# A selective-scan layer: gate one slot earlier, matmuls and loads in another order

## The chip, the cores and the metric

One NeuronCore of a Trainium2 chip runs the whole program. The metric is the device time in microseconds from the start to the end of one execution; lower is better.

## The reference

Two residual layers on x of shape (4, 256, 128, 128), float32. Nearly all of the time goes to the second one, a Mamba block on 16 sequences (4 images times 4 groups of 64 channels) of 16384 positions:

```python
x = x + _L0_conv_ref(_gn(x), ...)
x = x + _L1_conv_ref(_gn(x), ...)
# _L1_conv_ref, per sequence:
xz = x @ W_in.T; xc, z = xz[..., :DI], xz[..., DI:]         # DI = 128
xc = silu(depthwise_conv(xc) + b_conv)
dt = softplus((xc @ W_xproj.T)[..., :RK] @ W_dt.T + b_dt)
h_t = exp(dt*A) * h_{t-1} + dt * B_t * xc                    # NS = 16 states per channel
y = sum_n h[n] * C[n] + xc * D_par
y = (y * silu(z)) @ W_outp.T
yn = gelu(layernorm(y) @ W_fc1.T + b_fc1) @ W_fc2.T + b_fc2  # the feed-forward part
out = silu(batchnorm(W_out @ (yn + skip_scale * x)))
```

## The kernel before

Stages A and B (statistics, first layer) take the first 1.7 ms. Stage C, which the change touches, works in 128 units of 512 positions. A unit has two halves (j = 0, 1: channels 0 to 127 and 128 to 255), a half has two chunks (c = 0, 1: two groups of 64 channels), and a chunk has 16 states. So a unit is 64 products q = 0 to 63, and every engine's program is written out as 64 **slots** per unit: `for j in range(2): for s in range(NQ)` with NQ = 32. Below, slot 20 of the second half is slot 52 of the unit.

For product q the work is: ScalarE makes the decay exp(dt*A) (L657, 6 slots ahead); VectorE makes the drive B*(dt*xc) into PSUM (L1114, one slot ahead) and runs the scan (L1123); GpSimd multiplies the state with C (L419, "product"), behind a small copy of the last state in odd slots (L413); TensorE adds the product to the bank Y with an identity matmul (L877, "sum"), 4 slots later. The first sum of a chunk has a matmul with the diagonal of D ahead of it (L874), which starts bank Y anew and so waits for the gate of the chunk before. Once per chunk VectorE makes dt*xc (L1100, "dt_x", both operands in SBUF) and later the gate Y*silu(z) (L1131), which waits for the 16th sum of its chunk.

B and C reach SBUF in rings of 8 rows, in loads of two rows (L301, 512 KB each, issued by SyncE): a load of B waits for the drives that free its place, a load of C for the products on GpSimd that free its place. All stand in one in-order queue, with the shifted copies of xn (L321) at slots 28 and 40.

Between those steps run the front of the next half (normalisation, projections L789, L807, L813, convolution L799, and the softplus, whose sums on GpSimd are L425, L433, L439) and the back of the last half: output projection, norm (GpSimd L448 makes yn), three feed-forward matmuls (L840), the last of them (L847), Gelu on ScalarE (L623 for the first half of the hidden units, L626 for the second), the second layer (L854, L858), and once per unit the last projection (L865) and its SiLU (L645). Tables of slot numbers (`F_...`, `B_...`, `U_...`) say in which slot each step is emitted, on every engine alike; on an engine the emitted order is the order of execution.

Of the kernel before, what the change touches and what calls it, by code (L numbers as in the profile page):

```python
# [13 lines left out]
P = 128  # L14
# [4 lines left out]
DM, DI, NS, KC, RK = 64, 128, 16, 4, 4  # L19
T = 512  # L20
NU = NB * HW // T
UPB = HW // T
NQ = 2 * NS
# [7 lines left out]
RING, RGRP = 8, 2  # L31
NGRP = RING // RGRP
DEEP = 8
LEAD_DRV, LEAD_EXP, LAG = 1, 6, 4
DBANKS, DU_BANK, Y_BANK, W_BANK, V_BANK = 3, 3, 4, 5, 7

F_Z, F_ZC, F_CONV, F_SILU, F_BC, F_BCC, F_DT, F_ABS, F_E, F_LN = 0, 1, 2, 7, 8, 9, 10, 11, 12, 14
F_X1, F_X2, F_DTS = 13, 17, 19
B_YZ, B_OUTP, B_YMC, B_YVAR, B_YRSTD, B_YN = LAG + 1, 9, 10, 11, 13, 15
B_FC1, B_GELU, B_FC1L, B_FC2, B_XI, B_XK = 18, 20, 21, 24, 26, 29  # L40
U_HAT, U_MEAN, U_SQ, U_VAR, U_RSTD, U_XG, U_XN, U_XN1 = 2, (3, 5), (4, 6), 7, 8, (11, 30), 13, 31
U_WOUT, U_FIN, U_RES = 29, 31, 3
S_LOADX, S_STORE, S_SHIFT = 0, 22, (28, 40)
# [2 lines left out]
def exists(u):  # L46
    return not isinstance(u, int) or 0 <= u < NU


def next_of(u, j):  # L50
    return (u, 1) if j == 0 else (u + 1, 0)


def last_of(u, j):
    return (u, 0) if j == 1 else (u - 1, 1)
# [15 lines left out]
def split_slot(slot):  # L71

    return slot // (2 * NQ), slot % (2 * NQ)


def build(nc, x, w_conv, gamma, beta, g_norm, b_norm, g_norm1, b_norm1, W_inT, W_cv, b_conv, W_xp, W_xpT, W_dtT,
          b_dt, A_log, D_par, W_outpT, skip, W_fc1T, b_fc1, W_fc2T, b_fc2, W_outT, bn_g, bn_b, bn_m, bn_v, out):
    with ExitStack() as ctx:
# [3 lines left out]
        def sem(name):  # L82
            return ctx.enter_context(nc.semaphore(name))
# [3 lines left out]
        bcd = nc.dram_tensor("bc_scratch", (2, 2, 2, NS, T), F32, kind="Internal").ap()  # L87
# [12 lines left out]
        brep, crep = [arena[:, k * RING * T:(k + 1) * RING * T].rearrange("p (r t) -> p r t", t=T) for k in range(2)]  # L100
# [115 lines left out]
        q_bload = [sem(f"q_B_loaded{i}") for i in range(NGRP)]  # L216
        q_cload = [sem(f"q_C_loaded{i}") for i in range(NGRP)]
        q_exp, q_drv, q_scan = sem("q_decay_ready"), sem("q_drive_ready"), sem("q_scanned")
        q_prod, q_sum, q_du = sem("q_product_ready"), sem("q_summed"), sem("q_du_ready")
# [26 lines left out]
        def _(sp):  # L246
# [41 lines left out]

            sp.wait_ge(s_c, 1)

            def load_bc(u, g):
                q = g * RGRP
                j, c, n = q // NQ, q // NS % 2, q % NS
                r = g % NGRP
                if q % NQ == 0:
                    sp.wait_ge(p_bcst, 16 * (2 * u + j + 1))
                    sp.sem_inc(q_turn, 1)
                for rep, loaded, used, w in ((brep, q_bload, q_drv, 0), (crep, q_cload, q_prod, 1)):
                    if not (isinstance(u, int) and u == 0 and q < RING):
                        sp.wait_ge(used, u * (2 * NQ) + (q - RING + RGRP))  # L300
                    sp.dma_start(rep[:, r * RGRP:(r + 1) * RGRP, :].rearrange("p r t -> p (r t)"),  # L301
                                 bcd[j, c, w, n:n + RGRP, :].rearrange("(a r) t -> a (r t)", a=1).to_broadcast(
                                     [P, RGRP * T])).then_inc(loaded[r], 16)

            def store_out(b, t, u):
                sp.wait_ge(u_res, u * 16 + 16)
                sp.dma_start(outv[bass.ds(b, 1), :, :, bass.ds(t * T, T)].rearrange("b p j t -> p b j t"),
                             fin[:, :, :].rearrange("p (a j) t -> p a j t", a=1)).then_inc(u_out, 16)
# [20 lines left out]
            whole = 2 * NQ // RGRP  # L329
            late = whole * 3 // 4  # L330

            def beside(u, g):

                slot = g * RGRP
                if exists(u + 1):
                    if slot == S_LOADX:
                        load_x(u + 1)
                    for j in range(NJ):
                        if slot == S_SHIFT[j]:
                            shift(u + 1, j)  # L340
                for j in range(2):
                    fu, fj = next_of(u, j)
                    if slot == j * NQ + S_STORE and exists(fu):
                        bc_store(fu, fj)

            def turn(b, t, v):
                for g in range(whole):
                    load_bc(v + 1, g)
                    beside(v + 1, g)
                    if g == late:  # L350
                        store_out(b, t, v)
# [3 lines left out]
            bc_store(0, 0)  # L355
            shift(0, 1)
            for g in range(whole):
                load_bc(0, g)
                beside(0, g)
            with sp.Fori(0, NB - 1) as b:  # L360
                with sp.Fori(0, UPB) as t:
                    turn(b, t, sp.snap(b * UPB + t))
            with sp.Fori(0, UPB - 2) as t:
                turn(NB - 1, t, sp.snap(t + (NB - 1) * UPB))
            turn(NB - 1, UPB - 2, NU - 2)
            store_out(NB - 1, UPB - 1, NU - 1)
            sp.wait_ge(u_out, 16 * (NU + 1))

# [338 lines left out]
        def _(pe):  # L707
# [35 lines left out]
            with pe.Fori(0, NB) as b:  # L743
                for j in range(NJ):
                    pe.wait_ge(s_diag, b * NJ + (j + 1))
                    for k in range(NP):
                        n = b * (NJ * NP) + (j * NP + k)
# [45 lines left out]
            def conv(u, j, c):  # L793
                s = 2 * u + j
                if c == 0:
                    pe.wait_ge(p_zc, s + 1)
                    pe.wait_ge(u_shift[j], 32 * (u + 1))
                for k in range(2):
                    ins = pe.matmul(W[c], wconv[:, c, k, :], xn[:, j, c, 2 * k + 1:2 * k + 1 + T],  # L799
                                    start=(k == 0), stop=(k == 1))  # L800
                if c == 1:
                    ins.then_inc(p_conv, 1)
# [66 lines left out]
            def total(u, q):  # L869

                n, c, j = q % NS, q // NS % 2, q // NQ
                if n == 0:
                    wait(pe, k_yz, (2 * u + j) * 2 + c)
                    pe.matmul(PS[:, Y_BANK, :], dgd[:, :], xc[:, j, c * T:(c + 1) * T], start=True, stop=False,  # L874
                              skip_group_check=True)
                pe.wait_ge(q_prod, u * (2 * NQ) + q + 1)
                pe.matmul(PS[:, Y_BANK, :], ident[:, :], prod[:, q % DEEP, :], start=False,  # L877
                          stop=(n == NS - 1), skip_group_check=True).then_inc(q_sum, 1)

            def emit(u):  # L880
                for j in range(2):
                    fu, fj = next_of(u, j)
                    bu, bj = last_of(u, j)
                    for s in range(NQ):
                        for q in range(s - LAG - 2, s - LAG + 1):

                            if q + max(0, 2 - q % NS) == s - LAG:
                                du, qq = split_slot(j * NQ + q)
                                if exists(u + du):
                                    total(u + du, qq)  # L890
                        if exists(fu):
                            for step, at in ((proj_z, F_Z), (proj_dt, F_DT), (proj_bc, F_BC)):
                                if s == at:
                                    step(fu, fj)
                            for c in range(2):
                                if s == F_CONV + c:
                                    conv(fu, fj, c)
                        if exists(bu):
                            for step, at in ((out_proj, B_OUTP), (y_var, B_YVAR), (fc1, B_FC1), (fc1_last, B_FC1L), (fc2, B_FC2)):
                                if s == at:  # L900
                                    step(bu, bj)
                        if j == 0:
                            for i in range(NJ):
                                if s == U_MEAN[i] and exists(u + 1):
                                    norm_centre(u + 1, i)
                            if s == U_VAR and exists(u + 1):
                                norm_var(u + 1)
                            if s == U_WOUT and exists(u - 1):
                                w_out(u - 1)
# [10 lines left out]
        def _(dve):  # L920
# [77 lines left out]
            for i in range(NI):  # L998
                v = w9[:, i * KK:(i + 1) * KK]
# [49 lines left out]
            with dve.Fori(0, NB) as b:  # L1049
# [6 lines left out]
                for j in range(NJ):  # L1056
# [6 lines left out]
                    for k in range(NP):  # L1063
                        n = b * (NJ * NP) + (j * NP + k)
# [68 lines left out]
            def emit(u):  # L1133
                for j in range(2):
                    bu, bj = last_of(u, j)
                    for s in range(NQ):
                        du, q = split_slot(j * NQ + s + LEAD_DRV)
                        if exists(u + du):
                            drive_q(u + du, q)
                        if exists(u):  # L1140
                            scan_q(u, j * NQ + s)
                        if s == B_YZ and exists(bu):
                            y_gate(bu, bj, 1)
                        if s == NS + B_YZ and exists(u):
                            y_gate(u, j, 0)

            emit(-1)
# [37 lines left out]
```

## Time and profile before

| | us |
|---|---|
| median of 3 runs | 17482.93 (17482.34 to 17488.95) |
| the profiled execution | 17497.52 |
| its span | 17496.0 |
| first scan of stage C | 1695.9 |
| last scan of stage C ends | 17458.7 |

The profile is of one execution. A page gives busy times over the whole span, groups by line, and the chain of work that ended last; the timeline gives single instructions with the idle time of the engine ahead of them in brackets and what ended it. The engines' instructions overlap by some 0.08 us in the trace: a scan of 1.27 us and a drive of 0.67 us together take 1.77 us.

### The profile page before, as it was taken

What the parts mean: (1) busy time and instruction counts of PE and PEld (TensorE: products, weight loads), DVE (VectorE), ACT (ScalarE), POOL (GpSimd) and SP (SyncE); (2) the same over time, 40 slices, a digit from 0 to 9 for tenths busy, and PEclk for the clock granted to TensorE, in tenths of its full rate; (3) what the DMA queues carried; (4) which work ended last, traced back from release to release, by engine and by line L of the source; (5) the groups of instructions that cost most, each with busy time, mean ns of one, the idle gap of its engine ahead of it and who ended that gap; (6) DMA issues with size and microseconds to landing.
All of it is one profiled execution on the core that took longest, in us unless ns stands there. A gap on an engine that the chain in (4) does not pass through costs nothing.

```text
span 17496.0 us, 198937 instructions
## 1 busy us (share of the span) xinstructions
PE 15152.8 (87%) x33842; PEld 5676.7 (32%) x33842; DVE 16748.0 (96%) x18597; ACT 12367.2 (71%) x16724; POOL 13684.8 (78%) x14673
## 2 busy tenths in 40 slices
PE   1776889999988989889888988899989998999888
PEld 0332333333333333333333333333333333333333
DVE  8887999999999999999999999999999999999999
ACT  0112777777777777777777777777777777777776
POOL 0001888888888888888888888888888888888887
PEclk9898888889888888998988899898898889888898
DMA  4333888888888888888888888888888888888887
GB/s 174 111 116 121 293 291 293 288 295 293 290 292 289 291 288 296 291 294 291 293 291 290 292 291 295 289 293 291 294 291 291 291 290 295 292 292 289 291 293 262
DMA packets 1353751, 4807.98 MB, mean 275 GB/s; under 512 B 157016, under 2 KB 157536, under 8 KB 1337312
## 3 DMA queue, kind: packets, MB, share of 16 engines
q1 hardware_dynamic: 1317856, 4673.21, 78.7%
q0 software_dynamic: 35840, 134.23, 3.0%
q14 instruction: 44, 0.36, 0.0%
q8 instruction: 11, 0.18, 0.0%
HBM read 4571.69 MB, written 167.77 MB: 271 GB/s over the span
## 4 chain that ended last, share of the span: by engine, by line
PE 26%; DVE 22%; issue 20%; POOL 16%; ACT 14%; DMA 1%; DVEq 1%; POOLq 0%; ACTq 0%; SPq 0%
POOL arena L419 13%; DVE arena L1123 12%; PE PS L877 12%; ACT arena L657 5%; DVE arena L1075 4%; PE PS L799 2%; PE PS L772 2%; PE PS L874 2%; DVE PS L1114 2%; ACT xn L559 1%; PE PS L847 1%; POOL rlu L425 1%; PE PS L854 1%; ACT vab L569 1%; PE PS L807 1%
## 5 line engine op out<-in xcount | busy, mean ns | idle before, releaser
L419 POOL TENSOR_TENSOR arena<-arena 128x512 f32<-128x512 f32 x8192 | 10550.8, 1292 | 1045.5 <-DVE arena L1123 996.6
L1123 DVE TENSOR_TENSOR_SCAN arena<-arena,init,PS 128x512 f32<-128x512 f32 x8192 | 10415.7, 1271 | 0.0
L877 PE MATMUL PS<-arena,ident 128*128 128x512 f32 x16384 | 8231.1, 639 | 3.5 <-POOL arena L419 3.2
L657 ACT ACTIVATE arena<-dt,aneg 128x512 f32<-128x512 f32 x8192 | 5457.4, 713 | 590.9 <-DVE arena L1123 568.5
L1114 DVE TENSOR_TENSOR PS<-arena,PS 128x512 f32<-128x512 f32 x8192 | 5547.0, 677 | 294.1 <-DMA arena<-bc_scratch 177.4
L877 PEld LDWEIGHTS PS<-arena,ident 128*128 128x128 f32 x16384 | 3216.7, 204 | 4877.0 <-issue 3771.0
L413 POOL TENSOR_TENSOR init<-arena,keepc 128x2 f32<-128x2 f32 x4096 | 777.8, 190 | 943.4 <-DVE arena L1123 941.9
L840 PE MATMUL PS<-yn,wfc 64*128 64x512 f32 x1536 | 759.2, 853 | 677.2 <-POOL yn L448 677.2
L393 POOL DMA_DIRECT2D x_scratch<-arena x64 | 48.4, 756 | 1587.5 <-DVEq L1079 1536.5
L753 PE MATMUL PS<-arena,dgw 128*128 128x512 f32 x2048 | 941.4, 620 | 322.4 <-DVE dgw L1061 177.7
L799 PE MATMUL PS<-xn,wconv 128*128 128x512 f32 x2048 | 990.1, 606 | 123.2 <-ACT vab L569 123.2
L632 ACT ACTIVATE xi<-PS 128x512 f32<-128x512 f32 x256 | 152.8, 597 | 1091.6 <-PE PS L858 1091.6
L847 PE MATMUL PS<-yn,wfc 64*128 64x512 f32 x512 | 530.1, 1137 | 453.4 <-ACT arena L623 452.6
L874 PE MATMUL PS<-xc,dgd 128*128 128x512 f32 x1024 | 804.2, 878 | 82.0 <-DVE yz L1131 79.2
L1075 DVE SCALAR_TENSOR_TENSOR arena<-arena,w 128x2048 f32<-128x2048 f32 x320 | 752.6, 2352 | 29.2 <-DVE arena L1068 16.6
L425 POOL TENSOR_TENSOR rlu<-rlu,vab 128x512 f32<-128x512 f32 x512 | 648.6, 1267 | 141.4 <-ACT vab L590 132.1
L514 ACT ACTIVATE arena<-arena,coef 128x2304 f32<-128x2304 f32 (+1 forms) x64 | 146.0, 2281 | 862.8 <-DVEq L1078 861.8
L626 ACT ACTIVATE arena<-PS,cols 128x512 f32<-128x512 f32 x512 | 323.6, 683 | 553.4 <-PE PS L847 553.4
L753 PEld LDWEIGHTS PS<-arena,dgw 128*128 128x128 f32 x2048 | 401.0, 198 | 862.2 <-issue 677.6
L433 POOL TENSOR_TENSOR rlu<-rlu,wlog 128x512 f32<-128x512 f32 x512 | 647.1, 1264 | 2.4 <-ACT wlog L600 2.4
L439 POOL TENSOR_TENSOR dt<-vab,rlu 128x512 f32<-128x512 f32 x512 | 647.3, 1264 | 0.0
L799 PEld LDWEIGHTS PS<-xn,wconv 128*128 128x128 f32 x2048 | 376.8, 192 | 692.2 <-issue 666.5
(159 smaller groups left out, 14419.4 us busy)
## 6 DMA issues: line engine op xcount, KB each, us to landing
arena<-bc_scratch SPq DMA_DIRECT2D x8192, 512.0 KB, 5.5
xn<-xn SPq DMA_DIRECT2D x512, 128.5 KB, 4.5
arena<-in_x SPq DMA_DIRECT2D x64, 1024.0 KB, 4.7
x_scratch<-arena POOLq DMA_DIRECT2D x64, 1024.0 KB, 4.6
xl<-x_scratch SPq DMA_DIRECT2D x128, 512.0 KB, 7.3
fin<-x_scratch POOLq DMA_DIRECT2D x128, 512.0 KB, 9.8
out_y<-fin SPq DMA_DIRECT2D x128, 512.0 KB, 6.1
arena<-in_x SPq DMA_DIRECT2D x48, 1152.0 KB, 5.0
```

The source lines that it names most:

```text
L413: pool.tensor_tensor(init[:, q - 1:q + 1], hst[:, r - 1:r + 1, T - 1:T].rearrange("p r a -> p (r a)"), keepc[:, :].to_broadcast([P, 2]), A ...
L419: pool.tensor_tensor(prod[:, r, :], hst[:, r, :], crep[:, q % RING, :], ALU.mult).then_inc(q_prod, 1)
L425: pool.tensor_tensor(rlu[:, t], rlu[:, t], vab[:, t], ALU.add).then_inc(p_x1, 1)
L657: act.activation(decay[:, q % DEEP, :], dt[:, j, c * T:(c + 1) * T], ACT.Exp, scale=aneg[:, n:n + 1]).then_inc(q_exp, 1)
L753: ins = pe.matmul(PS[:, 4 * (k % 2) + rb, :].rearrange("p (r c) -> p r c", c=WW), dgw[:, j, i, :], xh[k % 2][:, 4 * rb + dy:4 * rb + dy + ...
L799: ins = pe.matmul(W[c], wconv[:, c, k, :], xn[:, j, c, 2 * k + 1:2 * k + 1 + T], start=(k == 0), stop=(k == 1))
L840: ins = pe.matmul(dst, wfc1[c * DM:(c + 1) * DM, h * P:(h + 1) * P], yn[c * DM:(c + 1) * DM, :], start=True, stop=True)
L874: pe.matmul(PS[:, Y_BANK, :], dgd[:, :], xc[:, j, c * T:(c + 1) * T], start=True, stop=False, skip_group_check=True)
L877: pe.matmul(PS[:, Y_BANK, :], ident[:, :], prod[:, q % DEEP, :], start=False, stop=(n == NS - 1), skip_group_check=True).then_inc(q_sum, 1)
L1075: link_b(dve.scalar_tensor_tensor(out=acc, in0=xh[k % 2][:, dy:dy + PR, dx:dx + WW], scalar=w9[:, bass.ds(w0 + tap, 1)], in1=acc, op0=ALU. ...
L1114: dve.tensor_tensor(PS[:, drive_bank(q), :], brep[:, q % RING, :], PS[:, DU_BANK, :], ALU.mult).then_inc(q_drv, 1)
L1123: dve.tensor_tensor_scan(hst[:, q % DEEP, :], decay[:, q % DEEP, :], PS[:, drive_bank(q), :], init[:, q:q + 1], ALU.mult, ALU.add).then_in ...
```

## The change

1. The gate of the first chunk of each half is emitted in slot 20 (NS + LAG) and no longer in slot 21. That of the second chunk stays in slot 5 of the next half.
2. On TensorE the first two sums of the second chunk (q = 16 and 17 of the half), with the D matmul ahead of them, are emitted in slot 21 and no longer in slot 22. They then stand ahead of the last feed-forward matmul.
3. The three feed-forward matmuls (B_FC1) are emitted in slot 19 and no longer in slot 18, behind sum 15.
4. The GpSimd sums rlu + exp (F_X1) are emitted in slots 14 and 15 and no longer in 13 and 14.
5. SyncE issues load g of B, then load g-1 of C, in place of load g of B and load g of C.

```diff
-F_X1, F_X2, F_DTS = 13, 17, 19
-B_YZ, B_OUTP, B_YMC, B_YVAR, B_YRSTD, B_YN = LAG + 1, 9, 10, 11, 13, 15
-B_FC1, B_GELU, B_FC1L, B_FC2, B_XI, B_XK = 18, 20, 21, 24, 26, 29
+F_X1, F_X2, F_DTS = 14, 17, 19
+B_GATE, B_OUTP, B_YMC, B_YVAR, B_YRSTD, B_YN = (NS + LAG, LAG + 1), 9, 10, 11, 13, 15
+B_FC1, B_GELU, B_FC1L, B_FC2, B_XI, B_XK = 19, 20, 21, 24, 26, 29
...
                 for g in range(whole):
-                    load_bc(v + 1, g)
+                    if g:
+                        load_b(v + 1, g)
+                        load_c(v + 1, g - 1)
+                    else:
+                        load_b(v + 1, 0)
+                        load_c(v, whole - 1)
                     beside(v + 1, g)
...
-                            if q + max(0, 2 - q % NS) == s - LAG:
+                            if q + max(0, (1 if q % NQ >= NS else 2) - q % NS) == s - LAG:
                                 du, qq = split_slot(j * NQ + q)
...
-                        if s == B_YZ and exists(bu):
+                        if s == B_GATE[1] and exists(bu):
                             y_gate(bu, bj, 1)
-                        if s == NS + B_YZ and exists(u):
+                        if s == B_GATE[0] and exists(u):
                             y_gate(u, j, 0)
```

`load_b` and `load_c` are the two passes of the old loop over B and C as functions of their own, with the same waits.

TensorE, first half of a unit, slots 18 to 22, before (L877 are sums, L840 and L847 the feed-forward matmuls, L874 the D matmul):

```order
157 L877 MATMUL PS<-arena,ident 128x512
158 L838 REGISTER_ALU
159 L840 MATMUL PS<-yn,wfc 128x512 x3
160 L876 REGISTER_ALU
161 L877 MATMUL PS<-arena,ident 128x512
162 L847 MATMUL PS<-yn,wfc 128x512
163 L243 REGISTER_ALU
164 L874 MATMUL PS<-xc,dgd 128x512
165 L876 REGISTER_ALU
166 L877 MATMUL PS<-arena,ident 128x512
167 L876 REGISTER_ALU
168 L877 MATMUL PS<-arena,ident 128x512
```

and now (14 lines further down in the file):

```order
157 L891 MATMUL PS<-arena,ident 128x512
158 L890 REGISTER_ALU
159 L891 MATMUL PS<-arena,ident 128x512
160 L852 REGISTER_ALU
161 L854 MATMUL PS<-yn,wfc 128x512 x3
162 L243 REGISTER_ALU
163 L888 MATMUL PS<-xc,dgd 128x512
164 L890 REGISTER_ALU
165 L891 MATMUL PS<-arena,ident 128x512
166 L890 REGISTER_ALU
167 L891 MATMUL PS<-arena,ident 128x512
168 L861 MATMUL PS<-yn,wfc 128x512
```

Sum 15 has moved ahead of the three feed-forward matmuls, and D with two sums ahead of the last one.

GpSimd, second half of a unit, slots 45 to 47, before (L419 are products, L425 the moved sums, L448 the norm):

```order
329 L419 TENSOR_TENSOR arena<-arena 128x512
330 L424 ISA
331 L425 TENSOR_TENSOR rlu<-rlu,vab 128x512
332 L411 REGISTER_ALU
333 L419 TENSOR_TENSOR arena<-arena 128x512
334 L425 TENSOR_TENSOR rlu<-rlu,vab 128x512
335 L411 REGISTER_ALU
336 L413 TENSOR_TENSOR init<-arena,keepc 128x2
337 L419 TENSOR_TENSOR arena<-arena 128x512
338 L448 TENSOR_TENSOR yn<-yn,yrs 128x512
```

and now:

```order
328 L433 TENSOR_TENSOR arena<-arena 128x512
329 L425 REGISTER_ALU
330 L433 TENSOR_TENSOR arena<-arena 128x512
331 L438 ISA
332 L439 TENSOR_TENSOR rlu<-rlu,vab 128x512
333 L425 REGISTER_ALU
334 L427 TENSOR_TENSOR init<-arena,keepc 128x2
335 L433 TENSOR_TENSOR arena<-arena 128x512
336 L439 TENSOR_TENSOR rlu<-rlu,vab 128x512
337 L462 TENSOR_TENSOR yn<-yn,yrs 128x512
```

One product more stands ahead of the first of the two sums.

## Rows read from the trace of the kernel before

**Rows 1.** the page, busy time of each engine, share of the span, instructions
```profile
PE 15152.8 (87%) x33842; PEld 5676.7 (32%) x33842; DVE 16748.0 (96%) x18597; ACT 12367.2 (71%) x16724; POOL 13684.8 (78%) x14673
```

**Rows 2.** what VectorE waited for, whole run: us in total, times, longest
```profile
DVE PS L1114 <- DMA arena<-bc_scratch: 177.4, 127, 3.3
...
DVE yz L1131 <- PE PS L877: 122.9, 127, 3.3
```

**Rows 3.** VectorE by lines, 2000 to 17400 us: count, busy us, mean ns, idle
```profile
L1100 DVE TENSOR_TENSOR PS<-dt,xc 128x512 f32<-128x512 f32 x501 | 470.2, 939 | 0.0
```

**Rows 4.** timeline of VectorE at that load: start us, us, instruction, [idle before]
```profile
8032.67 1.27 DVE L1123 TENSOR_TENSOR_SCAN arena<-arena,init,PS 128x512 f32<-128x512 f32 x1
8034.89 0.69 DVE L1114 TENSOR_TENSOR PS<-arena,PS 128x512 f32<-128x512 f32 x1 [0.95 <-DMA arena<-bc_scratch]
```

**Rows 5.** timeline of the SyncE queue ahead of it
```profile
8022.82 5.36 SPq L301 DMA_DIRECT2D arena<-bc_scratch  x3
8028.29 1.12 SPq L321 DMA_DIRECT2D xn<-xn  x2
8029.52 0.52 SPq L301 DMA_DIRECT2D arena<-bc_scratch  x1
```

**Rows 6.** timeline of VectorE and GpSimd at the slow product (L1100)
```profile
8067.84 1.28 POOL L419 TENSOR_TENSOR arena<-arena 128x512 f32<-128x512 f32 x1
...
8069.20 1.27 POOL L425 TENSOR_TENSOR rlu<-rlu,vab 128x512 f32<-128x512 f32 x1
8069.31 1.72 DVE L1100 TENSOR_TENSOR PS<-dt,xc 128x512 f32<-128x512 f32 x1
```

**Rows 7.** the same two engines at another such product
```profile
8038.46 0.67 DVE L1100 TENSOR_TENSOR PS<-dt,xc 128x512 f32<-128x512 f32 x1
...
8038.62 1.64 POOL L419 TENSOR_TENSOR arena<-arena 128x512 f32<-128x512 f32 x1 [0.35 <-DVE arena L1123]
```

**Rows 8.** timeline of TensorE, slots 15 to 22
```profile
8015.28 3.45 PE L840 MATMUL PS<-yn,wfc 64*128 64x512 f32 x6 [2.52 <-POOL yn L448]
8018.66 2.08 PE L877 MATMUL PS<-arena,ident 128*128 128x512 f32 x2
8023.04 2.07 PE L847 MATMUL PS<-yn,wfc 64*128 64x512 f32 x2 [2.30 <-ACT arena L623]
```

**Rows 9.** engines in three stretches: us, busy, then PEclk, DMA share, GB/s
```profile
8016.00:8029.00 13.00, 10.70 (x15) 3.49 (x12) 13.00 (x16) 10.78 (x15) 13.00 (x14) 0.50 0.63 230
...
8045.00:8054.00 9.00, 8.08 (x21) 3.07 (x20) 8.07 (x11) 8.95 (x13) 7.46 (x9) 1.00 0.95 285
...
13586.30:13589.50 3.20, 3.20 (x5) 1.24 (x4) 3.20 (x5) 3.20 (x6) 2.70 (x5) 0.50 0.89 275
```

**Rows 10.** timeline of VectorE and ScalarE, slots 20 to 27
```profile
8020.88 0.67 DVE L1131 TENSOR_TENSOR yz<-PS,sz 128x512 f32<-128x512 f32 x1
...
8027.72 3.79 ACT L657 ACTIVATE arena<-dt,aneg 128x512 f32<-128x512 f32 x6
...
8030.90 1.27 DVE L1123 TENSOR_TENSOR_SCAN arena<-arena,init,PS 128x512 f32<-128x512 f32 x1
```

**Rows 11.** timeline of ScalarE, TensorE and VectorE, slots 30 to 37
```profile
8041.57 1.64 ACT L559 ACTIVATE xn<-xhat,cols 64x512 f32<-64x512 f32 x2 [1.11 <-POOL xhat L453]
...
8043.45 1.28 ACT L645 ACT_TABLE_LOAD   x1 [0.24 <-PE PS L865]
...
8046.34 1.13 PE L789 MATMUL PS<-xn,win 64*128 64x512 f32 x4 [0.42 <-ACT fin L645]
...
8052.76 0.69 DVE L1131 TENSOR_TENSOR yz<-PS,sz 128x512 f32<-128x512 f32 x1 [0.93 <-PE PS L877]
```

**Rows 12.** timeline of TensorE and VectorE in two other units
```profile
8175.41 0.69 DVE L1131 TENSOR_TENSOR yz<-PS,sz 128x512 f32<-128x512 f32 x1 [0.71 <-PE PS L877]
...
13584.86 1.13 PE L789 MATMUL PS<-xn,win 64*128 64x512 f32 x4 [2.52 <-ACT fin L645]
...
13592.21 0.69 DVE L1131 TENSOR_TENSOR yz<-PS,sz 128x512 f32<-128x512 f32 x1 [1.64 <-PE PS L877]
```

More of the change, by code:

```diff
@@ L289, in _, with load_ring @@
             sp.wait_ge(s_c, 1)
-            def load_bc(u, g):
+            def load_ring(u, g, w):
+                rep, loaded, used = ((brep, q_bload, q_drv), (crep, q_cload, q_prod))[w]
                 q = g * RGRP
@@ L294, in load_bc, with load_b, load_c @@
                 r = g % NGRP
-                if q % NQ == 0:
+                if q % NQ == 0 and w == 0:
                     sp.wait_ge(p_bcst, 16 * (2 * u + j + 1))
                     sp.sem_inc(q_turn, 1)
[L298 to L303, printed above, removed]
+                if not (isinstance(u, int) and u == 0 and q < RING):
+                    sp.wait_ge(used, u * (2 * NQ) + (q - RING + RGRP))
+                sp.dma_start(rep[:, r * RGRP:(r + 1) * RGRP, :].rearrange("p r t -> p (r t)"),
+                             bcd[j, c, w, n:n + RGRP, :].rearrange("(a r) t -> a (r t)", a=1).to_broadcast(
+                                 [P, RGRP * T])).then_inc(loaded[r], 16)
+            def load_b(u, g):
+                load_ring(u, g, 0)
+            def load_c(u, g):
+                load_ring(u, g, 1)
             def store_out(b, t, u):
@@ L357, in _ @@
             for g in range(whole):
-                load_bc(0, g)
+                load_b(0, g)
+                if g:
+                    load_c(0, g - 1)
                 beside(0, g)
@@ L365, in _ @@
             turn(NB - 1, UPB - 2, NU - 2)
+            load_c(NU - 1, whole - 1)
             store_out(NB - 1, UPB - 1, NU - 1)
```

## The prediction

> **What bounds the kernel now.** I read the page first: VectorE is busy 96% of the span, the others 71 to 87% [rows 1]. So what can be won is VectorE's idle time and whatever makes one of its instructions longer than it has to be. Then I read what VectorE waited for. In stage C two waits return once in nearly each of the 128 units: 177.4 us in 127 waits for a load of B, and 122.9 us in 127 waits of a gate for TensorE's sums [rows 2], or 1.40 and 0.97 us each. A third loss is no wait: the mean of dt_x is 939 ns over 501 instructions [rows 3], where a usual one takes 0.67 us [rows 7]. The excess is 0.27 x 501 = 135 us, and one of the four dt_x of a unit carries it, at 1.72 us [rows 6]: 1.05 us per unit. A unit is 123 us; these three are 3.4 us of it. All else that the change touches (TensorE's, ScalarE's, GpSimd's and SyncE's queues) matters only as far as it ends one of these or makes a new one.
>
> **The load.** VectorE stands 0.95 us before drive 30 in the unit shown [rows 4]; up to 3.3 us in others [rows 2]. In the SyncE queue this load, B(15), was issued at 8029.52, behind three ring loads (the last of them C(14), which waits for product 21 on GpSimd) and the two shift copies [rows 5]. Drive 23, which frees B's place, was over before the scan that is five ahead of scan 27 (8030.90 [rows 10], 1.77 us each), thus by 8022.1. So the load could have gone 7 us sooner; it was held by a C load whose trigger is late because GpSimd runs late in these slots. Now C(13) is ahead of it in place of C(14). The block of three loads began at 8022.82 with C(13) and went on with B(14) [rows 5]. In the new order the shift copies follow C(13), 1.12 us of issue plus the gaps, and B(15) goes at about 8024.5, 5 us earlier. The longest wait of any unit is 3.3 us. I take the whole 177 us as won, and 0.1 us x 127 = 13 us more, since a stall also breaks the overlap (8032.67 to 8034.89 is 2.22 us start to start, of which scan 1.27 and idle 0.95; without a stall the next drive starts 0.08 before the scan's end). C(g-1) now stands behind B(g), whose drive is done before C's product is, so C does not become later. Bounds: 190 us won, or 0 if the transfers themselves were the limit.
>
> **The slow dt_x.** It starts at 8069.31, 0.11 us after GpSimd's sum L425 (8069.20 to 8070.47), and lasts until 8071.03; that is 0.67 us after 8070.36, when GpSimd was about through [rows 6]. At the other place GpSimd starts 0.16 us after dt_x, and there GpSimd's product takes 1.64 us in place of 1.27 while dt_x keeps its 0.67 [rows 7]. So whichever begins second waits for the first. With the sum one product later, GpSimd is idle from the end of product 45 (8067.84 + 1.28 = 8069.12 [rows 6]) until scan 46 is over, some 0.1 us after dt_x has begun. dt_x goes first, and the pattern of rows 7 results: 1.05 us x 127 = 133 us won, or 0 if GpSimd were busy with a product there. The Trainium skill says the same of this pair (SBUF — State Buffer, "SBUF: two separate sides": a VectorE instruction with two SBUF inputs and a GpSimd one exclude each other for the whole instruction, and the first to start has it).
>
> The same mechanism takes something back. Once the load wait is gone, product 29 on GpSimd still runs when the dt_x of slot 31 starts: VectorE comes there 1 to 1.4 us sooner, GpSimd, which has a backlog, only about 0.5 us (in slots 14 to 16 it no longer idles for the softplus). In the second half GpSimd's backlog behind slot 48 grows by the 1.05 us that VectorE gains plus 0.3 us of the product now lengthened, and may just reach the dt_x of slot 63. I set 0.25 and 0.1 us for these two, 0.35 x 127 = 44 us lost (bounds 0 and 2 x 1.05 x 127 = 267 us, if both became as slow as that of rows 6).
>
> **Gate at slot 20, sums around the feed-forward.** The gate itself costs the same in either slot. It would start at 8020.88 - 1.77 = 8019.11 [rows 10]. Sum 15 ran from 8018.66 to 8020.74 behind the three matmuls L840, which had waited 2.52 us for GpSimd's yn [rows 8]. As yn is queued behind product 15 on GpSimd, sum 15 fits into that idle time: no wait at the gate. Left behind L840, it would have cost 20.74 - 19.11 = 1.6 us per gate. Then D and two sums (6 passes) start at about 8019.85, where TensorE idled until Gelu at 8023.04 [rows 8]. At the half clock of that stretch, 0.50 granted, 1.2 GHz [rows 9], two passes take 2.07 us [rows 8], so six take about 5.3 and end at 8025.1; the last feed-forward matmul starts 2.1 us later than now. Who waits for that: ScalarE's L626, and behind it the decays. The first of them, for scan 27, is ready at 27.72 + 0.71 = 8028.43 and used at 8030.90 [rows 10]: 2.4 us of room for 2.1. I cost it at nothing; each 0.1 us beyond the room would cost 13 us over all units. TensorE comes out of this 2.6 us or more ahead, as the D matmul and sums are no longer behind L847.
>
> **The gate that waits (slot 37).** Its chain runs backwards: sum 31, convolution, z's copy, projection L789, SiLU L645, and that needs both the last projection on TensorE (0.24 us of wait) and norm_out L559, which waited 1.11 us for GpSimd [rows 11]. With the load wait gone VectorE comes to this gate 1.4 us sooner. TensorE's side of the chain is 2.6 us sooner, enough; the side over GpSimd and L559 follows product 30 and so moves along with VectorE. Where this side already decides, the gate waits 0.71 us [rows 12]; that is the floor that remains. Now the clock. TensorE, being ahead, will idle ahead of L789 for the 0.42 us of now plus 2.6, less what L645 gains (about 1): 2 us or more. In a unit where that idle time was 2.52 us, the granted clock fell to 0.50 in the stretch behind it [rows 9, 12], and the gate waited 1.64 us [rows 12]: 0.93 us above the floor. I expect this in most units, 0.8 us on average. So the gate waits 0.71 + 0.8 = 1.5 us in place of 0.97: 0.53 x 127 = 67 us lost. Bounds: 0.26 x 127 = 33 us won (floor alone) to some 180 us lost (all of the 1.4 us given back). The Trainium skill has the half rate as TensorE's default that only activity releases (TensorE: Matmul & The Clock Gate, "Part 1: The HAM clock gate"); by it too, a TensorE that is done earlier can end up slower.
>
> **Sum.** -177 - 13 - 133 + 44 + 67 = -212 us, from 17497.5 of the profiled execution: 17286. The median of the runs is 14.6 us below the profiled one: 17271.
>
> **Rivals.**
> - *No clock loss.* If the idle time ahead of L789 stays too short or too scattered for the granted clock to fall, the gate keeps its floor: -177 - 13 - 133 + 44 - 33 = -312 us, 17171. For it: behind an idle time of 0.42 us [rows 11] the granted clock was 1.00 [rows 9]. Against: the 2.52 us of rows 12. Chance 0.25.
> - *The gate takes all the load wait back.* The clock falls in every unit and the gate waits 0.97 + 1.4 us. Only dt_x is won: -133 + 44 = -89 us, 17394. For it: such a chain stands right behind; against: it has a floor of 0.71 and a seen price of 0.93. Chance 0.15.
> - *The locks or the loads don't do what is said.* GpSimd is still busy when dt_x starts, or transfers were the limit: one of the two large terms stays, 17400 to 17450. Chance 0.07.
> - *Slower than before.* The half clock holds from L789 until sum 31: 12 passes at 0.43 us more each is 5.2 us, less the 0.5 us that TensorE idles there at full clock. That is 4.7 us per unit at the gate, where 2.5 us would cancel the gains (1.40 + 0.1 + 1.05 + 0.26 - 0.35): 2.2 x 127 = 280 us slower, 17765. It decides from a low stretch of about 5 us at this place; the one seen covers 3.2 us and more [rows 9]. A late L847 that starves scan 27 would add to it. Chance 0.05.
>
> **Numbers.** Forecast 0.48 (17210 to 17340 its own width). The range holds the forecast, the first rival and the second: 17130 to 17410. A measurement of this kernel tells 0.2%, some 35 us, from no change. Faster by more than that: 0.88; within: 0.05; slower: 0.07.
>
> **What would show it.** Right: no wait of the drive (now L1128) for bc_scratch; the mean of dt_x back to about 0.75 us; no wait of the gate in slot 20; the gate of slot 37 waiting about 1.5 us with the granted clock at 0.50 in part of the 10 us ahead. Wrong: a wait of scans for ScalarE's decays in slots 27 or 59, loads of B still landing last, dt_x at 1.7 us in another slot, or the idle time ahead of the projection (now L803) short and the clock full there, which is the first rival.

## The result and the profile after

| | before | after |
|---|---|---|
| median, us | 17482.9 (17481.0 to 17489.3, 6 runs) | 17381.7 (17377.4 to 17386.4, 6 runs) |
| ratio to before | | 0.994 [0.9931, 0.995] |
| span of the profiled execution, us | 17496.0 | 17384.9 |

The change makes the kernel 101 us faster, where 212 us were forecast. In the new file the lines of stage C stand 14 further down: gate L1145, drive L1128, scan L1137, dt_x L1114, sums L891, D matmul L888, products L433.

The page first, the row that answers to [rows 1]:

```profile
PE 14625.5 (84%) x33842; PEld 5563.7 (32%) x33842; DVE 16611.8 (96%) x18597; ACT 12337.5 (71%) x16724; POOL 13724.2 (79%) x14673
```

VectorE is busy 136 us less, so the stretched dt_x are gone, but its span shrank by only 111 us: it idles 25 us more. What it waited for (whole run: us in total, times, longest), the first rows of the list, against [rows 2]:

```profile
DVE yz L1145 <- PE PS L891: 328.5, 127, 3.1
DVE arena L1082 <- PE PS L767: 137.6, 8, 22.3
DVE PS L1128 <- DVE PS L1114: 106.2, 504, 0.2
```

and its group of dt_x, 2000 to 17400 us (count, busy us, mean ns, idle), against [rows 3]:

```profile
L1114 DVE TENSOR_TENSOR PS<-dt,xc 128x512 f32<-128x512 f32 x501 | 347.0, 693 | 0.0
```

The wait of 177.4 us for B has no row any more. dt_x lost 470.2 - 347.0 = 123 us. The gate, which waited 122.9 us, now waits 328.5, again 127 times: 2.59 us each for 0.97. Together: -177.4 - 123.2 + 205.6 = -95 us, of the 111 by which the span is shorter. (The remaining 16 are near the 13 that I had set for the overlap that a stall breaks.)

The same places in a unit as in the rows of before. SyncE and TensorE, slots 20 to 25 and 18 to 22, against [rows 5] and [rows 8]:

```profile
8091.81 5.38 SPq L301 DMA_DIRECT2D arena<-bc_scratch  x3
8097.29 1.12 SPq L327 DMA_DIRECT2D xn<-xn  x2
8098.52 18.43 SPq L301 DMA_DIRECT2D arena<-bc_scratch  x12
```
```profile
8081.02 7.03 PE L891 MATMUL PS<-arena,ident 128*128 128x512 f32 x16
8089.31 1.98 PE L854 MATMUL PS<-yn,wfc 64*128 64x512 f32 x6 [1.25 <-POOL yn L462]
8094.56 1.13 PE L888 MATMUL PS<-xc,dgd 128*128 128x512 f32 x2 [3.28 <-DVE yz L1145]
8095.52 3.54 PE L891 MATMUL PS<-arena,ident 128*128 128x512 f32 x4
8099.00 1.12 PE L861 MATMUL PS<-yn,wfc 64*128 64x512 f32 x2
```

B(15) goes out at 8098.52, in a unit whose first scan began at 8055.76: 42.8 us into the unit, where it was 48.5 (8029.52 less 7981.02). Sum 15 runs in front of L854, and D with its two sums fills what had been idle time. VectorE and GpSimd at the dt_x of slot 47, against [rows 6]:

```profile
8145.21 0.67 DVE L1114 TENSOR_TENSOR PS<-dt,xc 128x512 f32<-128x512 f32 x1
...
8145.37 1.64 POOL L433 TENSOR_TENSOR arena<-arena 128x512 f32<-128x512 f32 x1 [0.35 <-DVE arena L1137]
```

dt_x is first now, and GpSimd's product pays 0.37 us. Last, ScalarE, TensorE and VectorE in slots 30 to 37, against [rows 11]:

```profile
8115.32 1.64 ACT L573 ACTIVATE xn<-xhat,cols 64x512 f32<-64x512 f32 x2 [3.91 <-POOL xhat L467]
8116.97 1.28 ACT L659 ACT_TABLE_LOAD   x1
...
8113.52 2.74 PE L891 MATMUL PS<-arena,ident 128*128 128x512 f32 x6
8119.86 2.08 PE L803 MATMUL PS<-xn,win 64*128 64x512 f32 x4 [3.60 <-ACT fin L659]
...
8128.66 0.69 DVE L1145 TENSOR_TENSOR yz<-PS,sz 128x512 f32<-128x512 f32 x1 [3.09 <-PE PS L891]
```

and the engines in two stretches of that unit (us, busy of PE, PEld, DVE, ACT, POOL, then PEclk, DMA share, GB/s):

```profile
8114.00:8119.50 5.50, 2.26 (x6) 0.71 (x4) 5.50 (x7) 4.14 (x5) 4.79 (x7) 1.00 0.73 278
8119.60:8126.40 6.80, 6.54 (x10) 2.49 (x11) 5.97 (x7) 6.77 (x11) 5.95 (x8) 0.51 0.89 305
```

TensorE stands still for 3.60 us ahead of the projection L803, and from then on its granted clock is 0.51, the lower level of 1.2 GHz, for 6.8 us. These rows explain the gate's wait to the last step. Before, L789 began 8046.34, the gate could have begun at 8052.76 - 0.93 = 8051.83, and it began at 8052.76: the chain from projection to gate took 6.42 us and had 5.49. After, it began 8119.86, the gate could have begun at 8125.57 and began at 8128.66: 8.80 us, and it had 5.71. So nearly all of the added wait (2.16 us) is the chain's own length, 2.38 us more. In 85 of the 127 units the gate waits about 3.1 us; in 41 others about 1.5, as in the unit with TensorE's rows

```profile
8488.41 2.08 PE L803 MATMUL PS<-xn,win 64*128 64x512 f32 x4 [3.62 <-ACT fin L659]
...
8495.56 0.69 DVE L1145 TENSOR_TENSOR yz<-PS,sz 128x512 f32<-128x512 f32 x1 [1.44 <-PE PS L891]
```

where the clock was back at 1.00 after 3.4 us, behind a pause as long (3.62 us); what decides between the two is not shown:

```profile
8488.20:8491.60 3.40, 3.19 (x6) 1.20 (x7) 3.40 (x5) 3.37 (x5) 2.54 (x4) 0.51 0.82 255
8491.70:8496.00 4.30, 4.30 (x11) 1.89 (x10) 2.86 (x4) 4.28 (x8) 3.91 (x5) 1.00 1.03 361
```

Call a time at the granted clock of 0.50 a low stretch. One lies between 62 and 72 us of the unit (counted from its first scan) in all 127 units; before, it was there in 12 of 127. Over the whole execution it is the other way round: the mean granted clock rose from 0.90 to 0.94, and TensorE is busy 527 us less for the same instructions. So TensorE is faster over the whole, and slower just ahead of the gate that waits for it.

### The profile page after: what moved, and what is told of

Same layout as the page of the kernel before. It is cut to its first block, busy times and chain, and to the rows that moved or that the text cites. A ratio compares the mean times of both kernels' runs of the same rounds, so it can differ in the third digit from the quotient of the medians.

```text
span 17384.9 us, 199063 instructions
## 1 busy us (share of the span) xinstructions
PE 14625.5 (84%) x33842; PEld 5563.7 (32%) x33842; DVE 16611.8 (96%) x18597; ACT 12337.5 (71%) x16724; POOL 13724.2 (79%) x14673
## 4 chain that ended last, share of the span: by engine, by line
issue 28%; DVE 28%; POOL 24%; PE 11%; ACT 5%; DMA 1%; DVEq 1%; POOLq 1%; ACTq 0%; SPq 0%
POOL arena L433 17%; DVE arena L1137 16%; PE PS L891 5%; DVE arena L1089 4%; DVE PS L1128 3%; POOL rlu L439 2%; ACT arena L671 2%; PE PS L813 2%; DMA arena<-bc_scratch 1%; POOL init L427 1%; POOL dt L453 1%; PE PS L803 1%; POOL rlu L447 1%; POOL xhat L467 1%; DVE bnst L959 1%
## 5 line engine op out<-in xcount | busy, mean ns | idle before, releaser
L433 POOL TENSOR_TENSOR arena<-arena 128x512 f32<-128x512 f32 x8192 | 10611.3, 1302 | 1173.4 <-DVE arena L1137 1106.0
L1137 DVE TENSOR_TENSOR_SCAN arena<-arena,init,PS 128x512 f32<-128x512 f32 x8192 | 10395.6, 1269 | 0.0
L891 PE MATMUL PS<-arena,ident 128*128 128x512 f32 x16384 | 8132.2, 632 | 83.5 <-POOL arena L433 83.1
L1128 DVE TENSOR_TENSOR PS<-arena,PS 128x512 f32<-128x512 f32 x8192 | 5525.0, 674 | 116.5 <-DVE PS L1114 106.2
L891 PEld LDWEIGHTS PS<-arena,ident 128*128 128x128 f32 x16384 | 3151.4, 199 | 4791.5 <-issue 3634.5
L888 PE MATMUL PS<-xc,dgd 128*128 128x512 f32 x1024 | 708.2, 780 | 826.5 <-DVE yz L1145 822.2
L813 PE MATMUL PS<-xn,wconv 128*128 128x512 f32 x2048 | 1024.2, 623 | 158.7 <-ACT vab L583 158.7
L854 PE MATMUL PS<-yn,wfc 64*128 64x512 f32 x1536 | 543.1, 662 | 340.1 <-POOL yn L462 340.0
L803 PE MATMUL PS<-xn,win 64*128 64x512 f32 x1024 | 389.9, 843 | 466.3 <-ACT fin L659 459.6
L573 ACT ACTIVATE xn<-xhat,cols 64x512 f32<-64x512 f32 x512 | 413.9, 808 | 506.5 <-POOL xhat L467 503.1
L813 PEld LDWEIGHTS PS<-xn,wconv 128*128 128x128 f32 x2048 | 412.3, 206 | 783.4 <-issue 758.0
L1145 DVE TENSOR_TENSOR yz<-PS,sz 128x512 f32<-128x512 f32 x512 | 342.9, 670 | 328.5 <-PE PS L891 328.5
```

What stands on the lines that cost most here:

```text
L433: pool.tensor_tensor(prod[:, r, :], hst[:, r, :], crep[:, q % RING, :], ALU.mult).then_inc(q_prod, 1)
L1128: dve.tensor_tensor(PS[:, drive_bank(q), :], brep[:, q % RING, :], PS[:, DU_BANK, :], ALU.mult).then_inc(q_drv, 1)
L1137: dve.tensor_tensor_scan(hst[:, q % DEEP, :], decay[:, q % DEEP, :], PS[:, drive_bank(q), :], init[:, q:q + 1], ALU.mult, ALU.add).then_in ...
```

## The experiments

The theory: the gate of slot 37 takes back half the gain because TensorE, which is early now, idles 3.6 us ahead of L803, and the chain behind runs at 1.2 GHz. The rivals: the gate takes back what VectorE wins anywhere, whatever the clock; or the loads and the early dt_x simply bring less than their rows say; or, called 'late ScalarE' below, the last feed-forward matmul comes later now and pushes ScalarE's steps. Three numbers of each trace carry the comparison: the wait of drives for B, the wait of the gate, and the busy time of dt_x in the 2000 to 17400 us window. Ratios are medians over the runs of before taken in the same round, whose own median was 17480 to 17493 us; between rounds a difference of some 13 us says nothing.

| kernel | load wait | gate wait | dt_x | their sum | span | ratio to before |
|---|---|---|---|---|---|---|
| before | 177.4 | 122.9 | 470.2 | 770.5 | 17496.0 | 1 |
| before + load order | 0 | 211.4 | 531.0 | 742.4 | 17457.4 | 0.9981 [0.9972, 0.9991] |
| before + F_X1 | 275.5 | 132.7 | 344.5 | 752.7 | 17474.5 | 0.9988 [0.9978, 0.9997] |
| before + both | 0 | 3.0 | 753.7 | 756.7 | 17457.9 | 0.9982 [0.9972, 0.9991] |
| **after** | 0 | 328.5 | 347.0 | 675.5 | 17384.9 | 0.994 [0.9931, 0.995] |
| after, old load order | 113.2 | 289.3 | 343.1 | 745.6 | 17467.9 | 0.9989 [0.9979, 0.9998] |
| after, old F_X1 | 0 | 3.5 | 818.3 | 821.8 | 17529.6 | 1.0032 [1.002, 1.0044] |
| after, old B_FC1 | 0 | 389.1 | 347.4 | 736.5 | 17456.2 | 0.9987 [0.9977, 0.9996] |
| after, D and sums late | 0 | 378.3 | 364.4 | 742.7 | 17455.7 | 0.9982 [0.9973, 0.9992] |
| after + 4 idle matmuls, slot 39 | 0 | 322.5 | 458.2 | 780.7 | 17487.7 | 1.0003 [0.9993, 1.0012] |
| after + 2, slot 32 | 0 | 125.7 | 348.4 | 474.1 | 17186.7 | 0.9833 [0.9817, 0.985] |
| after, SiLU in slot 30 | 0 | 131.6 | 347.8 | 479.4 | 17184.5 | 0.9828 [0.9812, 0.9844] |
| after + 4, slot 32 | 0 | 99.6 | 349.0 | 448.6 | 17161.1 | 0.9811 [0.9795, 0.9827] |
| after, SiLU in 30, + 3, slot 34 | 0 | 13.9 | 350.2 | 364.1 | 17060.7 | 0.9754 [0.9738, 0.9771] |

From kernel to kernel the span follows the sum: with before as the base, it is off by 3 us (after, old load order) to 29 us (the last row) where the sum moves by up to 406. So nothing else of weight is in play where a kernel moves by 100 us or more. In the rows near before the rest can be as large as the effect: before + both has a sum 14 us lower and a span 38 us lower.

### Single parts on the kernel before

The load order alone:

```diff
-                    load_bc(v + 1, g)
+                    if g:
+                        load_b(v + 1, g)
+                        load_c(v + 1, g - 1)
...
```

> The kernel before with the new order of loads alone (B of g, then C of g-1). Both theories: no wait for bc_scratch, 190 us. Theory 'half clock' (the gate of slot 37 waits so long in the changed kernel because TensorE, 3.6 us idle ahead of the projection, then runs at the half clock): here TensorE has no lead, so it doesn't idle there; but VectorE comes 1.4 us sooner to a chain that still goes over the last projection, so the gate waits about 1.75 us in place of 0.97: -190 + 99 = -91 us, 17390. Theory 'late ScalarE' (it waits because the last feed-forward matmul is later and pushes ScalarE's steps): nothing here makes ScalarE late, gate 0.71 to 1.0 us, 17260 to 17300.

```profile
DVE yz L1145 <- PE PS L891: 211.4, 126, 3.3
```
```profile
L1114 DVE TENSOR_TENSOR PS<-dt,xc 128x512 f32<-128x512 f32 x501 | 531.0, 1060 | 0.0
```

17459.2 us in place of 17390. The gate's 1.68 us came as the theory said; the lock cost more: dt_x grew by 61 us, since the one of slot 31 meets GpSimd's product once VectorE comes earlier. Of 177 us, 31 were left. Next, F_X1 alone:

```diff
-F_X1, F_X2, F_DTS = 13, 17, 19
+F_X1, F_X2, F_DTS = 14, 17, 19
```

> The kernel before with the one number F_X1 = 14 for 13, nothing else. What the prediction says of this part: dt_x of slot 47 falls from 1.72 to 0.67 us, 133 us won, 17350 us. What the run with loads and sum together suggests as a rival: GpSimd, now with product 30 and 31 back to back, makes the dt_x of slot 31 slow instead, and the time stays at 17458 to 17483 us.

What VectorE waited for, two rows:

```profile
DVE PS L1114 <- DMA arena<-bc_scratch: 275.5, 127, 3.8
...
DVE yz L1131 <- PE PS L877: 132.7, 126, 2.8
```

17470.6 us in place of 17350. dt_x fell as forecast (470.2 to 344.5), but the load wait, which is set by when SyncE gets at B(15), rose by 98 us. The stretched dt_x of slot 31 did not appear here, so the rival's outcome came about for another reason than it named. Both together:

> The kernel before with the new order of loads and the GpSimd sums one product later, without any change of gate or of TensorE's order. Both theories: also the 133 us of the slow dt_x, so 133 us below the kernel with the loads alone. 'Half clock': 17260, faster than the whole change (17382), since TensorE gets no lead. 'Late ScalarE': 17130 to 17170.

The group of dt_x, and VectorE and GpSimd at slot 31:

```profile
L1114 DVE TENSOR_TENSOR PS<-dt,xc 128x512 f32<-128x512 f32 x502 | 753.7, 1501 | 0.0
```

```profile
8143.20 3.98 DVE L1114 TENSOR_TENSOR PS<-dt,xc 128x512 f32<-128x512 f32 x1
...
8142.90 2.51 POOL L433 TENSOR_TENSOR arena<-arena 128x512 f32<-128x512 f32 x2
8145.36 1.27 POOL L467 TENSOR_TENSOR xhat<-xcen,rstd 128x512 f32<-128x512 f32 x1
```

17458.1 us in place of 17260: a clear miss. dt_x lasts through three GpSimd instructions that follow each other without a pause (until 8146.63) and ends 0.55 us behind them. Over the run the dt_x of slot 31 takes 3.96 us on average. These 3.3 us are lost six slots ahead of the gate of slot 37, which then waits for nothing.

### Parts taken out of the changed kernel

```diff
-                    if g:
-                        load_b(v + 1, g)
-                        load_c(v + 1, g - 1)
...
+                    load_bc(v + 1, g)
```

> The changed kernel with the old order of loads (B and C of the same group together). If the load wait and the gate's wait add up, 127 times 1.4 us come back: 17560 us. Rival (the load wait, which comes seven slots ahead of the gate of slot 37, is taken out of the gate's wait, as both end by TensorE's and SyncE's clocks and not by VectorE's): the gate waits 2.6 - 1.4 = 1.2 us and the time is 17382 to 17400 us; then the new order of loads brought nothing in the changed kernel.

What VectorE waited for, two rows:

```profile
DVE yz L1131 <- PE PS L877: 289.3, 127, 3.1
...
DVE PS L1114 <- DMA arena<-bc_scratch: 113.2, 115, 2.8
```

17469.5 us, between the two: of 113 us of load wait the gate gives back 39. In the changed kernel the load order is worth 88 us, on the kernel before it was worth 31.

```diff
-F_X1, F_X2, F_DTS = 14, 17, 19
+F_X1, F_X2, F_DTS = 13, 17, 19
```

> The changed kernel with the sums of the products of slot 47 and of slot 15 back one product earlier (F_X1 = 13), so that dt_x meets GpSimd's product again: its record in slot 47 goes from 0.67 back to 1.72 us. If that is worth what the row of before says, 127 times 1.05 us come back: 17515 us. Rival, that VectorE only waits less for TensorE at the gate behind it: the wait of the gate shrinks by as much and the time stays at 17382 us within 20.

```profile
DVE yz L1145 <- PE PS L891: 3.5, 3, 2.8
```
```profile
L1114 DVE TENSOR_TENSOR PS<-dt,xc 128x512 f32<-128x512 f32 x500 | 818.3, 1637 | 0.0
```

17534.9 us, slower than before. The dt_x of slot 47 went back to 1.62 us on average and the one of slot 31 to 3.58; that is 471 us more, of which the gate's wait gave back 325. The first theory's size is near, but by two large terms it had not named. The exchange is real: what delays VectorE in slots 31 to 36 shortens the gate's wait. The low stretch ahead of the gate is still there in all 127 units; VectorE just comes too late to wait for it.

```diff
-B_FC1, B_GELU, B_FC1L, B_FC2, B_XI, B_XK = 19, 20, 21, 24, 26, 29
+B_FC1, B_GELU, B_FC1L, B_FC2, B_XI, B_XK = 18, 20, 21, 24, 26, 29
```

> The changed kernel with the first feed-forward matmul back at slot 18, ahead of sum 15 in TensorE's order. If that matmul still delays sums 14 and 15 beyond slot 20 of VectorE, the gate of slot 20 waits up to 1.1 us in each chunk that has it: 17400 to 17520 us, with a wait row of the gate that names about 250 gates. Rival: TensorE reaches slot 19 early enough at its full clock, the gate of slot 20 waits for nothing, and the time is that of the changed kernel, 17380 us within 15.

```profile
DVE yz L1145 <- PE PS L891: 389.1, 161, 3.1
```

17458.4 us. The time is in the expected range, but not by the 250 gates: of the 161 waits only 34 are of a first gate (slot 20 of either half), 29 us in all. That is half of the 61 us by which the gate waits longer than in the changed kernel; the other half is the gate of slot 37, at 2.83 us on average. The prediction's 1.6 us per first gate, for sum 15 left behind the feed-forward matmuls, did not come.

```diff
-                            if q + max(0, (1 if q % NQ >= NS else 2) - q % NS) == s - LAG:
+                            if q + max(0, 2 - q % NS) == s - LAG:
```

> The changed kernel with D and the first two sums of the second chunk back in slot 22 (the gate stays in slot 20, the feed-forward matmuls in slot 19). 'Half clock': TensorE's lead is gone, idle time ahead of the projection under 1 us, clock full there, gate of slot 37 about 1.75 us in place of 2.59: 107 us faster than the changed kernel, 17275. 'Late ScalarE': the last feed-forward matmul is early again, gate at its floor of 0.71 us, 17145. If the early sums were a gain as costed: slower than the changed kernel.

TensorE and VectorE, slots 32 to 37, and the windows view of that stretch:

```profile
8150.50 1.13 PE L803 MATMUL PS<-xn,win 64*128 64x512 f32 x4 [0.42 <-ACT fin L659]
...
8156.92 0.69 DVE L1145 TENSOR_TENSOR yz<-PS,sz 128x512 f32<-128x512 f32 x1 [3.00 <-PE PS L891]
```
```profile
8147.00:8157.00 10.00, 9.08 (x23) 3.50 (x22) 7.00 (x9) 9.35 (x13) 8.11 (x10) 1.00 0.98 294
```

17458.0 us in place of 17275, a miss that taught most. The clock is full and the chain takes its 6.42 us; but it has only 8153.92 - 8150.50 = 3.42 us, since TensorE comes late to everything ahead of it. So TensorE's early sums are worth 76 us even though they bring the pause. It is the same wait of 3.0 us with another cause: the row of waits alone can't tell a late start from a slow clock.

### The pause itself

Four matmuls whose result nobody reads, ahead of L803 in slot 32:

```diff
+                        if j == 1 and s == 0 and exists(u - 1):
+                            for _ in range(4):
+                                pe.matmul(V, ident[:, :], xi[:, 0, :], start=True, stop=True)
```

> The changed kernel with 4 matmuls more per unit on TensorE, into a free bank that nobody reads, in slot 32 ahead of the projection, where it idles 3.6 us; at full clock they take 0.86 us each, 3.4 us. 'Half clock': the granted clock stays at 1.00 there, the gate's wait falls from 2.59 us to its floor of 0.71 us, 1.88 x 127 = 239 us faster than the changed kernel: 17143. 'Late ScalarE': the projection still starts at the same time behind ScalarE's SiLU, no gain or a loss of up to 50 us: 17380 to 17430.

```profile
8147.88 3.60 PE L907 MATMUL PS<-xi,ident 128*128 128x512 f32 x8
8151.69 1.13 PE L803 MATMUL PS<-xn,win 64*128 64x512 f32 x4 [0.21 <-ACT fin L659]
...
8158.11 0.69 DVE L1148 TENSOR_TENSOR yz<-PS,sz 128x512 f32<-128x512 f32 x1 [0.71 <-PE PS L891]
```
```profile
8147.00:8158.00 11.00, 10.29 (x26) 4.04 (x25) 10.41 (x12) 10.78 (x14) 9.43 (x13) 1.00 0.91 292
```

17162.1 us: 220 us won by more work. 'Late ScalarE', which expected no gain, is out. The projection starts when it did (5.71 us ahead of the time at which the gate could begin, as in the changed kernel), and the chain is 6.42 us again, for 8.80. 0.71 us of wait are left. Half as many:

> The changed kernel with two matmuls of no use ahead of the projection of slot 32, where four gave 17162 us. Half-clock theory: TensorE's pause of 3.6 us ahead of that projection shrinks to about 1.9 us, so the clock still falls in part of the units or not at all: between 17165 and 17300 us, with the step of the gate short (1.4 us) in those units in which the granted clock stays at 1.00. Rival, that four filled matmuls helped by something other than the clock (order of the queue): the gain is in proportion to their number, 17270 us.

```profile
DVE yz L1148 <- PE PS L891: 125.7, 127, 2.8
```

17189.1 us: the pause is 1.9 us on average (0.6 to 3.5), and a low stretch lies between 62 and 72 us of the unit in 38 of 127 units. In the changed kernel it does in all 127, with four fillers in one, the last, which has no such gate behind it. Within this one run, whose order is the same in every unit, the gate waits 1.6 us in each of the 37 units with a low stretch ahead of it, and 0.7 us in each of the 89 at full clock. Half of the matmuls bring 193 of the 220 us, so the gain goes with the clock and not with their number. The control, the same four in slot 39 (`s == 7` for `s == 0`), behind the gate:

> Control for the four matmuls of no use: the changed kernel with the same four in slot 39, behind the gate of slot 37, where the pause ahead of the projection stays as it is. Half-clock theory: pause 3.6 us and clock at 0.50 behind it as in the changed kernel, 17382 us within 25. Rival (any more work for TensorE per unit keeps the clock up, wherever it stands): near the 17162 us that the same four gave ahead of the projection.

```profile
8147.41 2.08 PE L803 MATMUL PS<-xn,win 64*128 64x512 f32 x4 [3.56 <-ACT fin L659]
...
8156.13 0.69 DVE L1148 TENSOR_TENSOR yz<-PS,sz 128x512 f32<-128x512 f32 x1 [3.03 <-PE PS L891]
```
```profile
8147.20:8153.60 6.40, 6.19 (x9) 2.38 (x10) 5.90 (x7) 6.37 (x10) 5.54 (x8) 0.50 0.98 279
```
```profile
L1117 DVE TENSOR_TENSOR PS<-dt,xc 128x512 f32<-128x512 f32 x500 | 458.2, 916 | 0.0
```

Pause, clock and the gate's wait (322.5 us) stay as in the changed kernel. The rival is out. The time is 17495.2, not the 17382 that I expected: 39 of the dt_x take over 1.5 us, 31 of them in slot 63, which is +111 us. Why GpSimd is in their way there was not followed up. Now the cause of the pause, ScalarE's order:

```diff
-U_WOUT, U_FIN, U_RES = 29, 31, 3
+U_WOUT, U_FIN, U_RES = 29, 30, 3
```

> The changed kernel with the final SiLU one place earlier in ScalarE's order (slot 30 for 31). TensorE's projection of slot 32 waits for that SiLU; if it is done about a decay's time earlier, TensorE's pause shrinks from 3.6 us to some 2.5 us and the chain to the gate of slot 37 starts 1 us sooner: the gate waits 1.5 us at most for 2.6, 17250 us at the half clock, and 17060 us if the clock does not fall at all. Rival: the SiLU's own input is not ready a slot earlier, ScalarE's decays behind it come late instead, and the time is 17380 us or more.

TensorE and VectorE of a unit in which the gate waits:

```profile
8158.81 1.13 PE L803 MATMUL PS<-xn,win 64*128 64x512 f32 x4 [0.42 <-ACT fin L659]
...
8164.63 3.07 PE L813 MATMUL PS<-xn,wconv 128*128 128x512 f32 x4 [2.78 <-ACT vab L583]
...
8169.20 0.69 DVE L1145 TENSOR_TENSOR yz<-PS,sz 128x512 f32<-128x512 f32 x1 [2.81 <-PE PS L891]
```
```profile
8165.40:8168.80 3.40, 3.40 (x5) 1.35 (x4) 1.00 (x1) 3.38 (x6) 2.49 (x3) 0.50 0.78 304
```

17181.6 us, between the two sizes expected, as the clock falls in part of the units. The SiLU no longer stands behind norm_out L573, which waits for GpSimd. But the pause moved on: 2.78 us ahead of the convolution L813, which waits for z's copy L583. A low stretch lies there in 46 of the 126 units that have such a gate, and in each of the 46 the gate waits, up to 2.9 us; in the other 80 the clock is full and the gate waits for nothing. So I filled that pause:

```diff
-U_WOUT, U_FIN, U_RES = 29, 31, 3
+U_WOUT, U_FIN, U_RES = 29, 30, 3
...
+                        if j == 1 and s == 2 and exists(u - 1):
+                            for _ in range(3):
+                                pe.matmul(V, ident[:, :], xi[:, 0, :], start=True, stop=True)
```

> The changed kernel with the final SiLU in slot 30 and three matmuls of no use ahead of the convolution of slot 34. With the SiLU alone TensorE's pause moved from the projection to that convolution (2.8 us of waiting), and in one unit of three the granted clock still fell behind it and the gate waited 2.9 us. Half-clock theory: with the pause filled the gate waits in no unit, 17184 - 132 = 17055 us. Rival (the gate's wait in those units comes from something that happens every third unit, such as a refill, and the clock only goes with it): 17180 us again.

```profile
8109.63 2.74 PE L907 MATMUL PS<-xi,ident 128*128 128x512 f32 x6
8112.57 1.98 PE L813 MATMUL PS<-xn,wconv 128*128 128x512 f32 x4 [0.20 <-ACT vab L583]
```
```profile
DVE yz L1148 <- PE PS L891: 13.9, 11, 2.8
```

17060.6 us, where 17055 were expected, 0.9754 [0.9738, 0.9771] of before: 321 us below the changed kernel, and the fastest of all. The rival, 17180, is out. The low stretch is left in one unit, the last, which has no such gate; the 11 gates that still wait (1.2 us, most of them) do so at the full clock, and why they do was not followed up.

## Why the prediction was right, and where it was wrong

Right:
- *The load.* The wait is gone, 177.4 us of it, because B(15) is issued 5.7 us earlier (forecast 5); with the old order in the changed kernel 113.2 us of it come back.
- *The slow dt_x.* 0.67 us in slot 47, GpSimd's product 1.64: the pattern of [rows 7], as forecast.
- *Gate at slot 20.* It waits for nothing. D and its sums fit in, and no scan waits for a decay: the one for scan 27 is ready 2.15 us ahead at the least, the one for scan 59 0.81 us.

Too dear: *the lock elsewhere.* I set 0.35 us per unit, 44 us. The dt_x of slot 31 has 0.74 us, that of slot 63 0.68: 0.08 us, 10 us. That it is this small hangs on the other parts: in the two kernels in which the gate hardly waits, the dt_x of slot 31 takes 3.58 and 3.96 us on average. Too dear, too, was the price of leaving sum 15 behind L840: 1.6 us per gate were said, and the kernel with that order loses 29 us there in some 250 gates.

**The step that failed** is "So the gate waits 0.71 + 0.8 = 1.5 us in place of 0.97: 0.53 x 127 = 67 us lost". The mechanism is the one that ran; its size was 206 us, beyond even the 180 us that I had set as the bound. The floor was right (0.71 us in the run with four fillers, full clock). The 0.8 us was not, for two reasons. I put TensorE's lead at "2.6 us or more" and then used 2.6. In the unit shown, TensorE's last sum ended 5.9 us ahead of the gate's turn before (8045.92 to 8051.83) and 9.3 us after (8116.26 to 8125.57), and VectorE itself came 1.0 us sooner in the unit: 4.4 us of lead, of which the earlier SiLU took 1.2 back. That is the pause of 3.6 us for "2 us or more". And I took the price from one unit of before, whose low stretch covered 3.2 us; the other units of before with a low stretch there have the same price, a gate that waits 1.6 us. Behind a pause of 3.6 us it covered up to 6.8 us, and the chain lost 2.38 us, three times the 0.8; that holds in two units of three, the lower price in the third. The average is 2.59 - 0.78 = 1.81 us, by the gate's mean with full clock (99.6 / 127 = 0.78).

With 206 for 67 and 10 for 44, the sum of the prediction gives -177 - 13 - 133 + 10 + 206 = -107 us; the span says -111.

The rivals: the first, no clock loss, did not happen, but four idle matmuls, which make its condition true for every such gate, gave 17162 (it said 17171). The second, 17394, came nearest, and its condition is what was measured: the clock falls in all 127 units, and the gate waits 2.59 us where it said 0.97 + 1.4 = 2.37. I gave it 0.15. Only its heading, that the gate takes the load wait back, is not the cause: filling the pause takes the wait away though VectorE comes just as early. Some exchange between the parts there is, as the kernels with an old part show (39 of 113 us, 325 of 471). The slower side needed 2.5 us above the floor of 0.71; the measured loss is 2.59 - 0.71 = 1.9. Its condition, a low stretch of 5 us or more, was met in 85 units, but its price was half of the 4.7 us said: the four passes of the projection lose 0.24 us each and not 0.43 ((2.08 - 1.13) / 4), and the clock is back at about 8126.4, ahead of the last passes.

The Trainium skill (TensorE: Matmul & The Clock Gate, "Part 1: The HAM clock gate") has the half rate return with too little activity; the trace agrees, with 0.51 granted behind 3.60 us of pause.

## What to carry to other kernels

When a change makes TensorE early, look for where it will wait next, and what runs behind that pause: here four useless matmuls of 0.9 us gave back twice what the change itself had won. Split a wait into late start and long chain before naming its cause: projection to gate took 6.42 us or 8.80, and the waits of 3.0 and 3.1 us looked alike. And don't add up single gains of parts that sit on a ring of engines: one part alone gave 22 to 31 us, the same part in its company 88 to 153.

## What was not expected of the hardware

- The lock between dt_x and GpSimd did not change hands between GpSimd instructions that follow without a pause: dt_x was stretched to 3.98 us behind three of them, and to 3.96 us on average over that run. By the Trainium skill (SBUF — State Buffer, "SBUF: two separate sides") whichever starts first has the pair "for the whole instruction"; the trace agrees for one instruction (1.72 us), and shows here that the loser can lose several in a row.
- The unit's length settles on one value: with the load order alone, with load order and F_X1, and without the early sums, more than 120 of the 126 units measured take 122.8 to 122.95 us, most of them 122.88, though in one the gate waits for 3 us in all and in another for 378. The low stretches of the clock stand at the same place in each unit then. That the one causes the other was not tested.
